# Attention stacks moved in one row per partition, high rows apart from mixed rows, and filler products on TensorE

### What does this kernel compute?

```python
h = _ln(x, ln1_g, ln1_b)                       # self-attention, 16 heads of 16
q, k = rope(h @ sa_wq + sa_bq) * scale, rope(h @ sa_wk + sa_bk)
a = _attn(q, k, h @ sa_wv + sa_bv, causal)
x = x + (a @ sa_wo + sa_bo)
h = _ln(x, ln2_g, ln2_b)                       # cross-attention, keys and values from y
q, k = rope(h @ ca_wq + ca_bq) * scale, rope(y @ ca_wk + ca_bk)
a = _attn(q, k, y @ ca_wv + ca_bv)
x = x + (a @ ca_wo + ca_bo)
h = _ln(x, ln3_g, ln3_b)                       # feed-forward, width 1024
x = x + (gelu(h @ fc1_w + fc1_b) @ fc2_w + fc2_b)
scores = x @ y^T                               # second attention and output
ti = softmax(scores) @ y
out = tanh(concat([x, ti]) @ trans_W + trans_b) + x
```

### What does the change do?

The parts tile grows from 4 rows of 256 to 14 rows of 128 and holds the high parts twice, so that each stack DMA takes 2 KB that lie side by side in a partition. The second copy is made by GpSimd (high_again: stages d_s, d_c, one 128x512 multiplication by one an attention). The twelve DMAs are now four of high rows, which wait only for the high copy, and eight of mixed rows, which wait for the second copy and for the low parts; SyncE issues the four and four of the eight, ScalarE the other four. The transposes write q and k of a half beside each other. TensorE's queue gets 248 filler products (warm, warm0: products into a PSUM bank, whose results nothing reads) at 59 places, most of them in the first four tiles and the last two. The order of stages on all engines, the choice of PSUM banks and many explicit waits are written anew; the set of other stages is the same.

```diff
...
-        parts = {c: sb(f"parts_{c}", [P, 4, E], F32R) for c in "sc"}
-        stack_t = {c: sb(f"stack_t_{c}", [P, 2, 2, G, P], F32R) for c in "sc"}
+        parts = {c: sb(f"parts_{c}", [P, 14, P], F32R) for c in "sc"}
+        stack_t = {c: sb(f"stack_t_{c}", [P, PAIRS, 2, P], F32R) for c in "sc"}
...
-        zd_s, zd_c = [[sem(f"zd_{c}{i}") for i in range(2)] for c in "sc"]
-        sd_s0, sd_s1, sd_c0, sd_c1 = [[sem(f"sd_{c}{i}") for i in range(2)] for c in ("s0_", "s1_", "c0_", "c1_")]
+        zd_s, zd_c = [sem(f"zd_{c}") for c in "sc"]
+        sd_sa, sd_s0, sd_s1, sd_ca, sd_c0, sd_c1 = [sem(f"sd_{c}") for c in ("sa", "s0", "s1", "ca", "c0", "c1")]
...
-            def stacks(c, half, t, landed):
-
+            def stack_rows(c, part, x):
+
+                return sp.dma_start(stack_t[c][part:P:4, 2 * x:2 * x + 2, :, :].rearrange("p n a q -> p (n a q)").bitcast(F32),
+                                    parts[c][32 * x:32 * x + 32, 4 * part:4 * part + 4, :].rearrange("p n q -> p (n q)").bitcast(F32))
+
+            def high_rows(c, t, landed):
+                for x in range(4):
+                    stack_rows(c, 0, x).then_inc(landed, 16)
+
+            def mixed_rows(c, half, t, landed):
                 for x in (2 * half, 2 * half + 1):
-                    for part, of in enumerate((slice(0, 4, 2), slice(1, 3), slice(0, 4, 3))):
-                        sp.dma_start(stack_t[c][part:P:4, :, half, 2 * (x % 2):2 * (x % 2) + 2, :].rearrange("p a g q -> p a (g q)").bitcast(F32),
-                                     parts[c][32 * x:32 * x + 32, of, :].bitcast(F32)).then_inc(landed[t % 2], 16)
+                    for part in (1, 2):
+                        stack_rows(c, part, x).then_inc(landed, 16)
+
+            def sdas_(t):
+                if t >= 1:
+                    sp.wait_ge(s["p2s1"], t)
+                high_rows("s", t, sd_sa)
 
             def sds0_(t):
-                sp.wait_ge(s["l_s"], t + 1)
                 if t >= 1:
                     sp.wait_ge(s["p2s0"], t)
-                stacks("s", 0, t, sd_s0)
+                mixed_rows("s", 0, t, sd_s0)
+
+            def sdac_(t):
+                if t >= 1:
+                    sp.wait_ge(s["p2c1"], t)
+                high_rows("c", t, sd_ca)
 
             def sdc0_(t):
+                sp.wait_ge(s["d_c"], t + 1)
                 sp.wait_ge(s["l_c"], t + 1)
-                if t >= 1:
-                    sp.wait_ge(s["p2c0"], t)
-                stacks("c", 0, t, sd_c0)
+                mixed_rows("c", 0, t, sd_c0)
 
             def store_(t):
                 sp.wait_ge(s["fout"], t + 1)
...
+            ldc_(5); ldx_(4); sp.wait_ge(*setup("lo_sv")); l_wf1_(0); ldx_(5); ldxt_(3); sp.wait_ge(s["h_s"], 1)
+            sdas_(0); sp.wait_ge(s["d_s"], 1); sp.wait_ge(s["l_s"], 1); sds0_(0); ldxt_(4); zds_(0); ldxt_(5)
+            sp.wait_ge(s["d_s"], 2); sds0_(1); sdas_(1); ldxt_(6); ldx_(6); zds_(1); sp.wait_ge(s["h_c"], 1)
+            sdac_(0); sdc0_(0); sds0_(2); sdas_(2); ldxt_(7); zdc_(0); ldx_(7); zds_(2); sp.wait_ge(s["h_c"], 2)
...
+            def warm0(count):
+                for _ in range(count):
+                    pe.matmul(C0[:, 0:P], vaug["c"][3][:, 0:P], vaug["c"][3][:, 0:P], start=True, stop=True,
+                              skip_group_check=True)
+
+            def warm(count):
+
+                for _ in range(count):
+                    pe.matmul(C0[:, :], w_hi["sqk"][:, 0, 0:P], w_hi["sqk"][:, 0, :], start=True, stop=True, skip_group_check=True)
 
...
-                        a, b = [stack_t[c][rows, i, half, g, :] for i in ((1, 0) if turned else (0, 1))]
+                        a, b = [stack_t[c][rows, G * half + g, i, :] for i in ((1, 0) if turned else (0, 1))]
...
+            def turned_parts(c, out):
+                for j in range(KC):
+                    for qk in range(2):
+                        w = pe.transpose(out[:, (2 * j + qk) * P:(2 * j + qk + 1) * P], qkf[c][:, (2 * qk + j) * P:(2 * qk + j + 1) * P], ident)
+                return w
+
             def trs_(t):
-                transposes(bank("trs", t), qkf["s"], 2 * KC).then_inc(s["trs"], 1)
+                turned_parts("s", bank("trs", t)).then_inc(s["trs"], 1)
 
             def trc_(t):
-                transposes(bank("trc", t), qkf["c"], 2 * KC).then_inc(s["trc"], 1)
+                turned_parts("c", bank("trc", t)).then_inc(s["trc"], 1)
 
             def p1s0_(t):
-                pe.wait_ge(sd_s0[t % 2], 96 * (t // 2 + 1))
+                pe.wait_ge(sd_s0, 64 * (t + 1))
+                pe.wait_ge(sd_sa, 64 * (t + 1))
                 scores("s", 0, False, False)
                 diagonal_mask(0, mask_bf).then_inc(s["p1s0"], 1)
 
             def p1s1_(t):
-                pe.wait_ge(sd_s1[t % 2], 96 * (t // 2 + 1))
...
+            pe.wait_ge(ld["wqk"], 16); pe.wait_ge(*setup("reps")); cm_sqk_(0); nb_sqk_(0); warm0(6)
+            pe.wait_ge(*setup("hi_sqk")); warm(6); pe.wait_ge(ld["wv"], 16); nb_sv_(0); cm_sv_(0); warm(3)
+            pe.wait_ge(*setup("b_sv")); fold1_(0); pe.wait_ge(*setup("cen_sv")); pe.wait_ge(ld["wc"], 16); nb_cq_(0)
+            pe.wait_ge(*setup("b_sqk")); cm_cq_(0); pe.wait_ge(*setup("vbt")); pe.wait_ge(ld["wo"], 32); fold2_(0)
+            warm(4); pe.wait_ge(*setup("b_cq")); qk_(0); pe.wait_ge(*setup("b_out")); pe.wait_ge(*setup("lo_ckv"))
+            kvc_(0); pe.wait_ge(*setup("lo_sv")); vs_(0); warm(9); pe.wait_ge(s["addqk"], 1); trs_(0)
+            pe.wait_ge(s["xt_lo"], 2); vs_(1); qk_(1); pe.wait_ge(ld["wf1"], 16); pe.wait_ge(s["v_s"], 2); bf1m_(0)
+            qk_(2); p1s0_(0); pe.wait_ge(s["addqk"], 2); trs_(1); pe.wait_ge(*setup("b_f1")); vs_(2); warm(1)
+            p1s1_(0); warm(9); pe.wait_ge(s["tqk"], 3); vcw_(0); warm(9); qk_(3); pe.wait_ge(s["ct_lo"], 2); vcw_(1)
+            pe.wait_ge(s["l_s"], 2); kvc_(1); warm(1); p2s0_(0); p2s1_(0); pe.wait_ge(s["ct_lo"], 3); vcw_(2)
+            warm(13); pe.wait_ge(s["exps0"], 1); pvs0_(0); pe.wait_ge(s["exps1"], 1); pvs1_(0); trs_(2)
+            pe.wait_ge(s["cw"], 3); vs_(3); warm(1); p1s0_(1); warm(1); y_s_(0); warm(3); pe.wait_ge(s["v_s"], 4)
...
+            p2c1_(15); pe.wait_ge(s["x3"], 14); warm(11); pe.wait_ge(s["expc0"], 16); pvc0_(15); pvc1_(15)
+            trfa_(12); warm(2); fy0_(12); pe.wait_ge(s["fatt_t"], 13); trf_(13); fy_(12); warm(2)
+            pe.wait_ge(s["ot_c"], 16); fs_(13); pe.wait_ge(s["norm_c"], 16); y_c_(15); warm(4); trfa_(13); warm(2)
+            fy0_(13); pe.wait_ge(s["fatt_t"], 14); fy_(13); warm(6); trx3_(15); warm(5); f1a_(14); f1b_(14)
+            warm(11); f2a_(14); f1a_(15); f2b_(14); f1b_(15); f2a_(15); f2b_(15); trf_(14); fs_(14); trfa_(14)
+            fy0_(14); trf_(15); pe.wait_ge(s["fatt_t"], 15); fy_(14); fs_(15); trfa_(15); fy0_(15)
             pe.wait_ge(s["fatt_t"], 16); fy_(15)
...
             def low_parts(c, bank):
 
-                return subtract(parts[c][:, 1:4:2, :], bank[:, :].rearrange("p (a n) -> p a n", a=2), parts[c][:, 0:4:2, :])
+                low = parts[c][:, 4:14, :].rearrange("p (a r) q -> p a r q", a=2)[:, :, 0:3:2, :]
+                return subtract(low, bank[:, :].rearrange("p (j a q) -> p a j q", j=KC, a=2),
+                                parts[c][:, 0:4, :].rearrange("p (j a) q -> p a j q", a=2))
...
             def h_s_(t):
                 act.wait_ge(s["trs"], t + 1)
-                copy(parts["s"][:, 0:4:2, :], bank("trs", t)[:, :].rearrange("p (a n) -> p a n", a=2)).then_inc(s["h_s"], 1)
+                if t >= 1:
+                    act.wait_ge(sd_sa, 64 * t)
+                copy(parts["s"][:, 0:4, :].rearrange("p a q -> p (a q)"), bank("trs", t)[:, :]).then_inc(s["h_s"], 1)
...
+            def stack_rows(c, part, x):
+
+                return act.dma_start(stack_t[c][part:P:4, 2 * x:2 * x + 2, :, :].rearrange("p n a q -> p (n a q)").bitcast(F32),
+                                    parts[c][32 * x:32 * x + 32, 4 * part:4 * part + 4, :].rearrange("p n q -> p (n q)").bitcast(F32))
+
+            def mixed_rows(c, half, t, landed):
+                for x in (2 * half, 2 * half + 1):
+                    for part in (1, 2):
+                        stack_rows(c, part, x).then_inc(landed, 16)
+
+            def sds1_(t):
+                mixed_rows("s", 1, t, sd_s1)
+
+            def sdc1_(t):
+                act.wait_ge(s["d_c"], t + 1)
+                act.wait_ge(s["l_c"], t + 1)
+                if t >= 1:
+                    act.wait_ge(s["p2c1"], t)
+                mixed_rows("c", 1, t, sd_c1)
+
...
+            def high_again(c):
+
+                again = parts[c][:, 5:11, :].rearrange("p (a r) q -> p a r q", a=2)[:, :, 0:3:2, :]
+                return times_one(again, parts[c][:, 0:4, :].rearrange("p (j a) q -> p a j q", a=2)[:, ::-1, :, :].bitcast(F32),
+                                 ones_f[:, :].unsqueeze(2).unsqueeze(3).broadcast_to([P, 2, KC, P]))
+
+            def d_s_(t):
+                pool.wait_ge(s["h_s"], t + 1)
```

(114 more changed lines are left out.)

553 lines of the change are left out of this document (239 added, 314 removed), and 17 rows, old and new, of tables (BANK_OF, names).

### What did one profiled run look like?

How to read it: one execution, slowest core, us unless ns; L and a number is a source line. 1 busy time by engine, 2 the same in 40 slices (tenths; PEclk the granted TensorE clock), 3 DMA queues, 4 the chain that set the end, 5 groups by cost and what they waited for, 6 DMA issues and landing times.

```text
span 548.0 us, 11188 instructions; the slowest of 8 cores (531.0 to 548.0 us)
## 1 busy us (share of the span) xinstructions
PE 467.4 (85%) x4408; PEld 379.7 (69%) x4408; DVE 357.4 (65%) x734; ACT 259.1 (47%) x478; POOL 154.5 (28%) x248
## 2 busy tenths in 40 slices
PE   3666978878799989899989989989898999869784
PEld 2455756666588777787778767877786778758573
DVE  3785476777775859667977787777756675734320
ACT  0223221223248644855395529542945466354543
POOL 0443051223223243315421533143312312311201
PEclk9795688789959999999999999998968899998898
DMA  7951213332405050404141414131312220220000
GB/s 220 322 152 31 68 48 99 79 79 69 117 22 126 17 145 17 127 21 126 41 121 28 129 37 99 32 96 50 78 41 60 69 69 12 59 67 2 16 5 21
DMA packets 45557, 41.31 MB, mean 75 GB/s; under 512 B 9888, under 2 KB 44064, under 8 KB 45120
## 3 DMA queue, kind: packets, MB, share of 16 engines
q1 hardware_dynamic: 30144, 28.00, 18.9%
q10 hardware_dynamic: 15360, 12.60, 9.4%
HBM read 12.51 MB, written 2.10 MB: 27 GB/s over the span
## 4 chain that ended last, share of the span: by engine, by line
PE 34%; DVE 16%; ACT 13%; ACTq 11%; issue 10%; SPq 8%; DMA 6%; POOL 3%; POOLq 0%; DVEq 0%
ACTq L1159 11%; PE sc L417 6%; SPq L279 5%; PE A L390 3%; PE A L391 3%; PE A L392 3%; ACT pt_c L1144 3%; DVE z_s L822 2%; PE C L390 2%; DMA stack_t_s<-parts_s 2%; DVE z_c L822 2%; ACT L1151 2%; DMA tqk<-in_ext 2%; ACT hid_x L1151 2%; PE C L391 2%
## 5 line engine op out<-in xcount | busy, mean ns | idle before, releaser
L417 PE MATMUL sc<-stack_t_s 64*128 64x128 f32 (+1 forms) x512 | 46.0, 302 | 6.4 <-DMA stack_t_s<-parts_s 6.1
L417 PEld LDWEIGHTS sc<-stack_t_s 64*128 64x128 f32 (+1 forms) x512 | 37.0, 204 | 18.6 <-issue 9.5
L417 PEld LDWEIGHTS sc<-stack_t_c 64*128 64x128 f32 (+1 forms) x512 | 34.9, 195 | 20.4 <-issue 16.1
L417 PE MATMUL sc<-stack_t_c 64*128 64x128 f32 (+1 forms) x512 | 43.5, 293 | 5.2 <-DMA stack_t_c<-parts_c 4.8
L822 DVE TENSOR_REDUCE z_s<-sc 128x8 fp32r<-128x1024 f32 x32 | 39.0, 1220 | 13.1 <-PE sc L406 13.0
L822 DVE TENSOR_REDUCE z_c<-sc 128x8 fp32r<-128x1024 f32 x32 | 38.9, 1214 | 10.1 <-PE sc L417 10.0
L1144 ACT ACTIVATE pt_s<-sc 128x1024 f32<-128x1024 f32 x32 | 32.3, 1023 | 22.8 <-PE sc L406 22.7
L1144 ACT ACTIVATE pt_c<-sc 128x1024 f32<-128x1024 f32 x32 | 32.4, 1027 | 11.4 <-PE sc L417 6.8
L1332 POOL TENSOR_TENSOR qkf_s<-tqk,consts 128x512 f32<-128x512 f32 x16 | 20.8, 1299 | 53.1 <-DVE tqk L808 36.2
L1332 POOL TENSOR_TENSOR qkf_c<-tqc,consts 128x256 f32<-128x256 f32 x16 | 13.6, 850 | 66.2 <-DVE tqc L808 66.1
L1338 POOL TENSOR_TENSOR rstd<-rstd,mhalf 128x1 f32<-128x1 f32 x48 | 29.5, 615 | 3.8
(11 more groups left out here) (283 smaller groups left out, 1413.2 us busy)
## 6 DMA issues: line engine op xcount, KB each, us to landing
stack_t_s<-parts_s ACTq DMA_DIRECT2D x96, 64.0 KB, 2.2
stack_t_s<-parts_s SPq DMA_DIRECT2D x96, 64.0 KB, 2.2
stack_t_c<-parts_c SPq DMA_DIRECT2D x96, 64.0 KB, 2.2
stack_t_c<-parts_c ACTq DMA_DIRECT2D x96, 64.0 KB, 2.3
rows_in<-in_x SPq DMA_DIRECT2D x16, 128.0 KB, 2.6
xt_f<-in_x_t SPq DMA_DIRECT2D x16, 128.0 KB, 2.3
rows_in<-in_ctx_t SPq DMA_DIRECT2D x16, 128.0 KB, 2.3
out<-o_out SPq DMA_DIRECT2D x16, 128.0 KB, 2.0
```

The lines of the kernel that those rows point to most:

```text
L417: mm = pe.matmul(sc[:, r, g * P:(g + 1) * P], a, b, start=(g == 0), stop=(last and g == G - 1), skip_group_check=True)
```

### How long did it take before?

| | |
|---|---|
| median of 3 runs | 547.57 us (546.98 to 566.45) |
| the profiled execution | 549.83 us |
| its span, slowest core (core 4) | 548.0 us (cores 531.0 to 548.0) |
| mean granted TensorE clock, core 4 | 0.903 (other cores 0.918 to 0.941) |
| TensorE matmul busy | 467.4 us, 85% |
| VectorE busy | 357.4 us, 65% |
| ScalarE busy | 259.1 us, 47% |
| GpSimd busy | 154.5 us, 28% |
| ScalarE's DMA issues in the chain that ended last | 11% |

### What did the forecast say?

TensorE was taken to bound the middle, while the start waited on chains through other engines at a low clock. From 547.6 us, -10 (start), -7 (stacks), -3 (middle) and +4 (added costs) gave 531.6 us, between 513 and 549.

### Faster or slower?

The edit cost 0.62% of the run time.

The changed kernel took 550.61 us (median of 20 runs, 546.07 to 583.65) against 547.43 us before (20 runs). The ratio is 1.0062, with a 95% interval of 1.0032 to 1.0091: slower by 0.6%, where 531.6 us was forecast. The profiled execution took 546.07 us, with spans of 537.7 to 544.2 us.

What follows compares the result with a forecast made beforehand.

Steps and rivals of the forecast that it cites:

- the sum: Whole kernel: 547.6 - 10 - 7 - 3 + 4 = 531.6 us, with 0.61 for faster by over 2%.
- The fillers hold the clock, -10 us: Start, 40 to 160 us: filler products raise the clock from 0.76 to about 0.95; half of 20 us counted, -10 us.
- The cleaner clock in the rest of the middle, -3 us: Rest of the middle, within 160 to 480 us: a cleaner clock gives perhaps -3 us.
- The fillers run past their waits, and the time is about 560 us: Rival: half of 57 us of fillers falls outside real waits, adding 28 us against 15 gained; 0.14 for slower.
- One more pass of GpSimd, +4 us with SyncE's eight issues and the fillers' overrun: Each attention: an extra 128x512 GpSimd pass, SyncE's eight issues for six, and fillers outlasting their waits cost +4 us.
- Four issues by ScalarE and not six, -7 us: Stack DMAs: last mixed row issued some 1.3 us earlier and ScalarE free sooner, -7 us over 32 attentions.

### Why was the prediction wrong?

**The main cause: a new order of the setup's loads, which the prediction left out.** It forecast 531.6 us, faster by 3%; measured were 550.6 us, a ratio of 1.0062 (1.0032 to 1.0091). It priced the fillers, the stack DMAs and the GpSimd copy, and said nothing of the rewritten order of the first loads. In the changed kernel x of tile 0 is loaded behind the feed-forward weights; VectorE stands 7.3 us for it with the low weights queued behind, and the first exponentials of tile 0 start at 69.1 us and not at 59.4. With the load order (and GpSimd's splits of the setup) put nearly back, and nothing else touched, they started at 59.0 us and the changed kernel took 541.5 us, a ratio of 0.9869 (0.9778 to 0.9960). So the late start cost 1.9 points, about 10.6 us by the ratios and 8.8 us by the mean span of the eight cores (542.8 and 534.0 us), and turned a faster kernel into a slower one. The step that failed is the sum: it took the diff's new orders for neutral and had no term for them. That is about half of the 19 us between forecast and measurement; the other half is about the size of the 7 us booked for the stacks and the 3 us booked for the middle, which no run shows as gains.

**The fillers hold the clock, -10 us: the mechanism was right, and the size depends on the order around them.** The clock from 40 to 160 us rose to 0.96 to 1.00, from 0.76 to 0.83 on the cores before. With all fillers taken out of the changed kernel it fell to 0.64 there on the slowest core and 0.69 to 0.80 on the others, and the kernel took 563.9 us, ratio 1.0348 (1.0289 to 1.0407): in the new order the fillers are worth 2.9 points, about 15.6 us. Nearly all of it comes from the first 169; without the 79 later ones the ratio was 1.0046 (1.0003 to 1.0089). In the kernel before, 43 fillers in the places where TensorE had stood idle gave a ratio of 0.9913 (0.9871 to 0.9955) by themselves, some 5 us.

The Trainium skill, page "TensorE: Matmul & The Clock Gate", section "What's actually happening", says that the low clock is the default state and activity lifts it. The traces agree: with fillers the clock from 40 to 160 us was 0.96 to 1.00 and 0.89 to 0.95, in the same two kernels without them 0.64 to 0.80 and 0.76 to 0.83.

**The cleaner clock in the rest of the middle, -3 us: there was nothing to gain.** From 160 to 480 us the clock was 0.98 to 0.99 on seven of the eight cores before, and 0.95 on the slowest, from which the prediction read it; in the changed kernel it was 0.97 to 0.99.

**The fillers run past their waits, and the time is about 560 us: the named rival was wrong.** The kernel became slower, but not for that reason: taking the fillers out made it slower still. A filler took 0.29 us on average (73.0 us for 248), more than the 0.23 us that the rival put in. TensorE busy 118.6 of 120 us, 41 of it fillers, looks like real work crowded out; yet without fillers 770 products were done in that stretch on the slowest core, and with them 887 real ones.

**One more pass of GpSimd, +4 us with SyncE's eight issues and the fillers' overrun: the copy is borne out, and the row shape brings nothing against it.** With 2 KB rows and the GpSimd copy alone, in the old order, the ratio was 1.0081 (1.0039 to 1.0123), about 4.4 us. The packets of the page fell from 45,557 to 33,272, but their time hardly did: the two queues took 18.9% + 9.4% = 28.3% of the engines before and 21.4% + 5.6% = 27.0% after; an issue by SyncE went from 0.61 to 0.58 us, a landing from 2.2 to 2.1 us. Against that stand 34.8 us of copying on GpSimd, at 1.09 us an attention in front of the mixed rows.

The Trainium skill, page "DMA: Bandwidth & Descriptors", section "Why small descriptors are slow (HBM only)", says that transfers within SBUF don't suffer the penalty of small descriptors; the landing of 2.1 us in place of 2.2 agrees.

**Four issues by ScalarE and not six, -7 us: no run shows this gain.** TensorE's waits for the stacks did fall, from 10.9 to 3.5 us, but the time didn't follow: without fillers the changed kernel was 3.5% slower than the kernel before. That ScalarE is free sooner holds within an order made for it: giving ScalarE its six issues back in the changed kernel cost 5.3 points (ratio 1.0594, 1.0531 to 1.0657), with its waits behind its own issues up from 13.1 to 30.5 us in front of one stage alone. Moving them to SyncE in the old order, with early high rows that wait for both halves of the stack, cost 16% (1.1616, 1.1555 to 1.1677), with SyncE's issues 15% of the chain. Neither number is the worth of the division; each shows what it costs to change the division under a fixed order.

**What stays open.** Without fillers the changed kernel is 3.5% slower than before. The loads account for 1.9 points, if they cost the same there (that wasn't run); the rest, about 1.6, is shared between the row shape with its copy (0.8 in the old order) and the stage order with the division, which no run separated. Nor does a run show that these two pay at all: the changed kernel with its loads repaired (0.9869, 0.9778 to 0.9960) and the kernel before with 43 fillers alone (0.9913) can't be told apart.

### What carries over to other kernels?

A diff that rewrites the order of every queue has more terms than its title: first follow the loads of the first tile to the first real product, since a late start in a kernel with a full TensorE can reach the end almost whole (9 to 11 us here, of 10.1 at the first exponentials). Fillers paid here where TensorE really waited and the granted clock was low, and their worth is seen by taking them out, not by their share of a full engine; 43 of them in measured gaps of the old kernel gave as much as the whole rewrite with its loads repaired, within the noise. How DMA issues are divided between engines and in what order the queues run are one decision: a division judged in the order made for another looks ruinous, 5% and 16% here.
